# Attention value products issued as 64-row halves in two row tiles of TensorE

## The chip, the cores and the metric

One Trainium2 chip, all 8 of its cores, four on each die. Every core runs the same program on its own share of the work and writes its own 2,048 output rows; nothing is exchanged between cores during the run. The metric is the device time of the slowest core in microseconds (us). A core has five engines that run side by side and meet only at semaphores: TensorE (PE in the rows, its weight loads PEld), VectorE (DVE), ScalarE (ACT), GpSimd (POOL) and SyncE (SP), which here only starts transfers.

## What is computed

Two sequences of 8,192 tokens of width 1,024 go through a layer with pre-norm attention (16 heads of 64, rotary embedding) and a gated mixture of 8 low-rank experts:

```python
x = x + attn(layernorm(x)) ; x = x + ffn(layernorm(x))
# attn
qkv = (x @ w_qkv).reshape(B, L, 3, H, D).transpose(2, 0, 3, 1, 4)
q, k = rope(q), rope(k)
attn = softmax(einsum('bhqd,bhkd->bhqk', q, k) * D ** -0.5)
out = einsum('bhqk,bhkd->bhqd', attn, v)
return out.transpose(0, 2, 1, 3).reshape(B, L, C) @ w_proj + b_proj
```

## The kernel before

Each core has 2,048 queries and all 8,192 keys of its sequence. The heads are taken in 8 pairs (HP). A pair has 256 **steps** (STEPS): 4 chunks of 512 queries (NQC) times 64 key tiles of 128 keys (KT), so there are 2,048 steps (NIT). The step number is J, and kt is J modulo 64, its place in its chunk. One step is:

- **scores** (lines 811 and 814): for each of the two heads a product of a 64 x 128 key tile and 64 x 512 queries. The first head's operands are on partitions 0 to 63 and the second's on 64 to 127, so the two products are put in two row tiles of the array, (0, 0) and (64, 0). They write the two banks of one of two buffers S.
- **exp** (line 1746, ScalarE): all 128 x 1,024 scores of a step in one instruction, to one of four buffers PT in SBUF (128 keys x two heads x 512 queries, bf16). It also waits until the value products have left the buffer that it overwrites.
- **outputs**, the value products (line 831): for each head (`ab`) and each of four groups of 128 queries (`j`) one product over all 128 keys. The weights are a 128 x 128 piece of PT, the moving operand 128 x 65 of V (64 columns and one of ones for the softmax sum). Head 0 accumulates in bank OA[0], head 1 in OA[1], over the 64 steps of a chunk.
- **side work**: pieces of other work that the planner `side_blocks` spreads over the steps. K and Q are projections for the next pair of heads (line 694, 512 columns each), V projections of later values (line 1000, 256 columns each), C1 and C2 the class token's own attention (lines 843 and 850), NK and NQ norms (line 703), and in the last pair of heads the output projection and part of the experts (W, P, M, E, R and transposes). Of the 2,048 steps 166 outside of kt = 0 have no side work; 235 begin theirs with C2, NK, NQ or the like, products with 2 weight columns; the others begin with 128-column weights.

The order on TensorE is written out by hand. Step J issues the scores of step J + 2 (after a wait for the exp of step J), then the value products of step J, then the step's side work. At kt = 0 it issues no value products, and at kt = 1 those of two steps. In between, VectorE takes the finished chunk out of OA (`chunk_out`: two reciprocals, line 1325, and two products, line 1328) and gives the banks back by `o_free`; the value products of kt = 1 wait for it. VectorE in turn waits for the chunk's last value products by `o_done`.

TensorE has a list of steps before the loop too (normalised x turned, first projections, until 236 us) and after it (the last expert work), which the change does not touch.

Of the kernel before, what the change touches and what calls it, by code (L numbers as in the profile page):

```python
# [22 lines left out]
KT, NG = L // 128, L // 512  # L23
VW = 130
STEPS = NQC * KT
NIT = HP * STEPS
# [176 lines left out]
def build_fused():  # L203
# [22 lines left out]
    with contextlib.ExitStack() as top:  # L226
        def sem(name):
            return top.enter_context(nc.semaphore(name=name))

        def sems(name, n):  # L230
            return [sem(f"{name}{i}") for i in range(n)]
# [4 lines left out]
        d_cs0, nmr_done, part, table = (sem(n) for n in (  # L236
            "d_cs0", "nmr_done", "part", "table"))
# [4 lines left out]
        d_vo, d_vb = sems("d_vo", 2), sems("d_vb", 4)  # L242
# [19 lines left out]

        s_done, exp_done, o_done, recip, o_free = (sem(n) for n in (
            "s_done", "exp_done", "o_done", "recip", "o_free"))

        xr_done, xcb_done = sem("xr_done"), sem("xcb_done")
        t_tr, t_ev, p_mm, p_add = (sem(n) for n in (
# [8 lines left out]
        def T(*a):  # L276
            return top.enter_context(nc.sbuf_tensor(*a))
# [3 lines left out]
        PT = [T(f"PT{i}", [128, 1024], BF16) for i in range(4)]  # L281
# [38 lines left out]
        with contextlib.ExitStack() as p1:  # L320
            def T1(*a):
                return p1.enter_context(nc.sbuf_tensor(*a))
# [8 lines left out]
            Kb, Vb = [T1("Kb0", [128, L], BF16)], [T1("Vb0", [128, KT * VW], BF16)]  # L331
# [99 lines left out]
        def wait_pos(e, s, v):  # L431
            if v > 0:
                e.wait_ge(s, v)  # L433
# [248 lines left out]
        def tensor_program(e):  # L682
# [8 lines left out]
            def project(hp, kind, s, c):  # L691

                o = (0 if kind == "K" else C) + c * 128
                return e.matmul(bank(kind, hp, s)[:],  # L694
                                wkq_s[hp % 2][:, o:o + 128],
                                xg_of(hp, s)[:, c * 512:(c + 1) * 512],
                                start=(c == 0), stop=(c == CH - 1))
# [8 lines left out]
            def q0_project(hp, p, col, c):  # L706
                return e.matmul(p[:, col:col + 1],
                                wkq_s[hp % 2][:, C + c * 128:C + c * 128 + 128],
                                xln0[:, c:c + 1], start=(c == 0),
                                stop=(c == CH - 1), skip_group_check=True)  # L710
# [39 lines left out]
            for g in range(NG):  # L750
                evacuated(e, 4 * g + 4)
                block("K", 0, g)
                for c in range(CH):
                    i = project(0, "K", g, c)
                i.then_inc(pr_done, 1)
                if g < NQC:
                    block("Q", 0, g)
                    for c in range(CH):
                        i = project(0, "Q", g, c)
# [12 lines left out]
                if g == 7:  # L772
                    p = block("cls")
                    e.wait_ge(cls_row, 1)
                    for c in range(CH):
                        i = e.transpose(p[:, c:c + 1],
                                        g_s[0:1, c * 128:(c + 1) * 128],
                                        idf_s[0:1, 0:1])
                    i.then_inc(pr_done, 1)
                if g == 8:  # L780
                    p = block("q0", 0)
                    e.wait_ge(pr_free, BLK["cls",] + 1)
                    for c in range(CH):
                        i = q0_project(0, p, 64, c)
# [18 lines left out]
            def scores(J):  # L803
                h, r = divmod(J, STEPS)
                qc, kt = divmod(r, KT)
                if r == 0:
                    e.wait_ge(rope, 20 * (h + 1))
                wait_pos(e, exp_done, J - 1)
                s = S[J % 2]
                k, q = Kb[h % 2], Qb[h % 2]  # L810
                e.matmul(s[:, 0:512], k[0:64, kt * 128:(kt + 1) * 128],  # L811
                         q[0:64, qc * 512:(qc + 1) * 512], start=True,
                         stop=True, tile_position=(0, 0))
                e.matmul(s[:, 512:1024], k[64:128, kt * 128:(kt + 1) * 128],  # L814
                         q[64:128, qc * 512:(qc + 1) * 512], start=True,
                         stop=True, tile_position=(64, 0)).then_inc(s_done, 1)

            def outputs(J):


                h, r = divmod(J, STEPS)
                qc, kt = divmod(r, KT)
                if h and qc == 0 and kt % 16 == 0:
                    e.wait_ge(d_vb[kt // 16], 16 * h)
                if J >= NIT - 2:
                    e.wait_ge(exp_done, J + 1)
                if kt == 0:
                    wait_pos(e, o_free, 2 * (J // KT))
                for ab in range(2):
                    for j in range(4):  # L830
                        i = e.matmul(  # L831
                            OA[ab][:, j * 65:(j + 1) * 65],
                            PT[J % 4][:, ab * 512 + j * 128:
                                      ab * 512 + (j + 1) * 128],
                            Vb[h % 2][:, kt * VW + ab * 65:
                                      kt * VW + ab * 65 + 65],
                            start=(kt == 0 and j == 0), stop=(kt == KT - 1),
                            skip_group_check=True)
                i.then_inc(o_done, 1)

            def cls_scores(h, i, p, k):
                kt = 16 * i + k
# [188 lines left out]
            for J in range(NIT):  # L1031
                if J + 2 < NIT:
                    scores(J + 2)


                if J % KT == 1:
                    outputs(J - 1)
                if J % KT:
                    outputs(J)
                for name, lo, hi in SIDE[J]:  # L1040
                    side(name, lo, hi)


            def turn_late(kind, tt):
# [763 lines left out]
        blk.sync(sync_program)  # L1808
        blk.gpsimd(gpsimd_program)
        blk.tensor(tensor_program)  # L1810
        blk.vector(vector_program)
        blk.scalar(scalar_program)
# [30 lines left out]
def run_fused(x, wqkv, wproj, bproj, wr, aw, bw):  # L1843
    consts, cosF, sinF = host_consts()
    nc = build_fused()
    wkq = np.stack([np.concatenate(
        [chunked(wqkv[:, o + 128 * h:o + 128 * h + 128]) for o in (C, 0)], 1)
# [38 lines left out]
```

## Time and profile before

| | us |
|---|---|
| median of 3 runs | 2446.6 (2444.37 to 2499.75) |
| span of the profiled execution, slowest core (core 1) | 2446.8 |
| the other cores' spans in it | 2439.2 to 2443.7 |
| exp busy time, line 1746 | 2084.2 |
| all of ScalarE busy | 2301.2 (94%) |
| TensorE busy, matmuls | 2256.9 (92%) |
| value products busy, line 831 | 855.7 (16,384 of them) |
| score products busy, lines 811 and 814 | 778.4 and 795.2 (2,048 each) |
| granted TensorE clock | 0.992 of full speed, mean |

A busy time is a union, so overlapping instructions are counted once, while "mean ns of one" is the whole duration of one. Matmuls overlap heavily, and so do consecutive exps: what a step costs an engine is the distance from start to start. In the views in order of time, a row merges a run of like instructions, with its start, the time until the last one ends, and their count.

### The profile page before, as it was taken

The page shows a single profiled execution, that of the slowest core. Times are in us where ns is not written, and L with a number is a line of the kernel's source. Part 1 is how long each engine was busy: PE and PEld are TensorE (multiplying, and loading weights), DVE is VectorE, ACT ScalarE, POOL GpSimd, SP SyncE. Part 2 cuts the span into 40 slices and gives each one's busy share as a digit, 9 for nine tenths or more (in the row PEclk, how much of TensorE's full clock was granted, in tenths as well). Part 3 has the DMA queues.
Part 4 walks back from the last instruction along what each step waited for, and adds up shares of the span by engine and source line. Part 5 has one row for each costly group of instructions (what it writes and reads, how often), then busy time and mean ns, then how long its engine had stood idle before and what let it go on. Part 6 is the DMA issues. An engine that isn't in the chain of part 4 may idle for free.

```text
span 2446.8 us, 68126 instructions; the slowest of 8 cores (2439.2 to 2446.8 us)
## 1 busy us (share of the span) xinstructions
PE 2256.9 (92%) x25937; PEld 1135.4 (46%) x25937; DVE 752.4 (31%) x1701; ACT 2301.2 (94%) x2433; POOL 486.8 (20%) x395
## 2 busy tenths in 40 slices
PE   5998999999999999999999999999999889898998
PEld 2444444444444444444444444444444445444444
DVE  5885322223222322132222322232213212134425
ACT  6987999999999999999999999999999999998982
POOL 2221311122111211131112211121113113112020
PEclk9999999999999999999999999999999999999999
DMA  8997443334333433324332432333334432200012
GB/s 253 272 276 221 132 139 119 101 96 132 117 103 94 133 120 111 109 84 156 110 110 82 138 126 92 88 108 119 120 122 121 154 105 82 51 27 27 36 36 104
DMA packets 101073, 289.18 MB, mean 118 GB/s; under 512 B 26507, under 2 KB 34829, under 8 KB 83734
## 3 DMA queue, kind: packets, MB, share of 16 engines
q1 hardware_dynamic: 96438, 265.43, 33.6%
q0 software_dynamic: 4320, 19.40, 3.6%
q8 instruction: 216, 3.54, 0.6%
q14 instruction: 99, 0.81, 0.1%
HBM read 255.20 MB, written 40.08 MB: 121 GB/s over the span
## 4 chain that ended last, share of the span: by engine, by line
ACT 45%; PE 39%; issue 11%; DVE 2%; ACTq 1%; DMA 1%; SPq 0%; POOL 0%; DVEq 0%; POOLq 0%
ACT PT L1746 42%; PE O L831 12%; PE S L811 11%; PE PR L694 4%; PE VP L739 2%; PE PR L1000 2%; PE PR L850 1%; ACT PT L1639 1%; PE PR L884 1%; DMA x<-xb 1%; ACTq L433 1%; ACT xg L1663 1%; PE PR L703 1%; PE PTX L730 1%; DVE t L1204 1%
## 5 line engine op out<-in xcount | busy, mean ns | idle before, releaser
L1746 ACT ACTIVATE PT<-S,Mb 128x1024 bf16<-128x1024 f32 x2048 | 2084.2, 1173 | 35.9 <-PE S L814 31.6
L811 PE MATMUL S<-Qb,Kb 64*128 64x512 bf16 x2048 | 778.4, 380 | 110.3 <-ACT PT L1746 79.5
L831 PE MATMUL O<-Vb,PT 128*128 128x65 bf16 x16384 | 855.7, 195 | 3.5 <-DVE oqm L1328 2.5
L831 PEld LDWEIGHTS O<-Vb,PT 128*128 128x128 bf16 x16384 | 612.6, 98 | 463.9 <-issue 463.9
L814 PE MATMUL S<-Qb,Kb 64*128 64x512 bf16 x2048 | 795.2, 388 | 0.0
L598 POOL TENSOR_TENSOR t<-sh,sin 128x512 f32<-128x512 f32 x160 | 203.1, 1269 | 1491.0 <-DVE sh L1198 1469.2
L811 PEld LDWEIGHTS S<-Qb,Kb 64*128 64x128 bf16 x2048 | 189.4, 93 | 605.2 <-issue 585.1
L694 PE MATMUL PR<-xg,wkq 128*128 128x512 bf16 x1280 | 428.5, 383 | 1.8 <-ACT xg L1663 1.3
L1198 DVE LOAD_MASK_SELECT sh<-PR x160 | 2.2, 14 | 811.0 <-PE PR L694 802.4
L1000 PE MATMUL PR<-wp_s,xg 128*128 128x256 bf16 x1024 | 183.2, 272 | 16.1 <-DVE t L1204 15.8
L814 PEld LDWEIGHTS S<-Qb,Kb 64*128 64x128 bf16 x2048 | 189.7, 93 | 0.0
L603 POOL TENSOR_TENSOR Kb<-t 128x512 bf16<-128x512 f32 x128 | 162.2, 1267 | 26.7 <-POOL t L598 26.5
L1386 DVE CAST vst<-PR 128x256 bf16<-128x256 f32 x128 | 51.6, 424 | 330.5 <-PE PR L1000 330.5
L694 PEld LDWEIGHTS PR<-xg,wkq 128*128 128x128 bf16 x1280 | 109.7, 99 | 28.8 <-issue 14.5
L739 PE MATMUL VP<-wv_s,xg 128*128 128x512 bf16 x512 | 122.4, 382 | 0.0
L1198 DVE STREAM_SHUFFLE sh<-PR 128x512 f32<-128x512 f32 x160 | 117.6, 735 | 2.0 <-issue 0.7
L1204 DVE TENSOR_TENSOR t<-PR,cos 128x512 f32<-128x512 f32 x160 | 107.9, 674 | 1.4 <-DMA cos<-cosK 1.4
L1217 DVE TENSOR_REDUCE kn<-PR 2x1 f32<-2x512 f32 x128 | 85.7, 670 | 14.4 <-PE PR L703 13.8
L1147 DVE BATCH_NORM_STATS2 bnb<-x 128x6 f32<-128x512 f32 x128 | 81.3, 676 | 17.3 <-DMA x<-xb 17.3
L1000 PEld LDWEIGHTS PR<-wp_s,xg 128*128 128x128 bf16 x1024 | 74.7, 98 | 25.5 <-issue 19.7
L1211 DVE TENSOR_TENSOR sq<-Kb 128x512 bf16<-128x512 bf16 x128 | 77.5, 606 | 8.2 <-POOL Kb L603 7.9
L1639 ACT ACTIVATE PT<-x,nmr,rstd 128x1024 bf16<-128x1024 f32 x64 | 77.8, 1242 | 0.4 <-DVE nmr L1164 0.4
(172 smaller groups left out, 1167.2 us busy)
## 6 DMA issues: line engine op xcount, KB each, us to landing
xg<-xscr SPq DMA_DIRECT2D x112, 1024.0 KB, 6.1
x<-xb SPq DMA_DIRECT2D x64, 512.0 KB, 6.8
cos<-cosK SPq DMA_DIRECT2D x112, 256.0 KB, 5.5
sin<-sinK SPq DMA_DIRECT2D x112, 256.0 KB, 5.6
xscr<-xg SPq DMA_DIRECT2D x16, 1024.0 KB, 6.5
Vb<-vscr SPq DMA_DIRECT2D x28, 520.0 KB, 8.0
xres<-xb POOLq DMA_DIRECT2D x16, 512.0 KB, 3.9
out<-xp SPq DMA_DIRECT2D x16, 512.0 KB, 2.6
```

Of the source, the lines that this page charges most:

```text
L598: e.tensor_tensor(out=t2b[r % 2][:], in0=shb[r % 2][:], in1=sinb[n % 2][:], op=ALU.mult).then_inc(t2_done, 1)
L603: e.tensor_tensor(out=rope_dst(hp, kind, s), in0=t1b[r % 2][:], in1=t2b[r % 2][:], op=ALU.add).then_inc(rope, 1)
L694: return e.matmul(bank(kind, hp, s)[:], wkq_s[hp % 2][:, o:o + 128], xg_of(hp, s)[:, c * 512:(c + 1) * 512], start=(c == 0), stop=(c == CH ...
L739: i = e.matmul(VP[v % 4][:], xg_of(0, g)[:, c * 512 + tl * 128: c * 512 + tl * 128 + 128], wv_s[:, c * 512:c * 512 + 512], start=(c == 0), ...
L811: e.matmul(s[:, 0:512], k[0:64, kt * 128:(kt + 1) * 128], q[0:64, qc * 512:(qc + 1) * 512], start=True, stop=True, tile_position=(0, 0))
L814: e.matmul(s[:, 512:1024], k[64:128, kt * 128:(kt + 1) * 128], q[64:128, qc * 512:(qc + 1) * 512], start=True, stop=True, tile_position=(6 ...
L831: i = e.matmul(OA[ab][:, j * 65:(j + 1) * 65], PT[J % 4][:, ab * 512 + j * 128: ab * 512 + (j + 1) * 128], Vb[h % 2][:, kt * VW + ab * 65: ...
L1000: i = e.matmul(p[:, t * 256:t * 256 + 256], xg_of(h + 1, name[2])[:, o:o + 128], wv1[:, c * 512 + col:c * 512 + col + 256], start=(c == 0) ...
L1198: e.stream_shuffle(shb[r % 2][:], p[:], [i ^ 1 for i in range(32)]).then_inc(shuf, 1)
L1204: e.tensor_tensor(out=t1b[r % 2][:], in0=p[:], in1=cosb[n % 2][:], op=ALU.mult).then_inc(pr_free, 1)
L1639: e.activation(out=PT[w % 4][:], in_=x_t[w % 8][:], func=AF.Identity, bias=nmr[g % 2][:, tl:tl + 1], scale=rstd[g % 2][:, tl:tl + 1]).then ...
L1746: e.activation(out=PT[J % 4][:], in_=S[J % 2][:], func=AF.Exp, bias=Mb[h % 2][:, qc:qc + 1], scale=LAM).then_inc(exp_done, 1)
```

## The change

The value products of a step are cut in two along the keys: instead of 8 products over 128 rows there are 16 over 64 rows, which go to row tiles (0, 0) and (64, 0) as the scores do. A step's 16 half products are issued in two parts of 8. In part 0 of step J one head gets its upper half (keys 0 to 63) and the other head its lower half, alternating; in part 1 each head gets the half that is missing. Within a part the two row tiles so always write different banks, and which head begins changes with J. Part 1 is issued one step later, before part 0 of the next step; only at kt = 63 it stands at the end of its own step, after the side work. `o_done` is now raised by part 1, and a new semaphore `o_half` by part 0; part 1 waits for it.

```diff
+        o_half = sem("o_half")
...
-            def outputs(J):
+            def outputs(J, part):
...
-                if h and qc == 0 and kt % 16 == 0:
-                    e.wait_ge(d_vb[kt // 16], 16 * h)
-                if J >= NIT - 2:
-                    e.wait_ge(exp_done, J + 1)
-                if kt == 0:
-                    wait_pos(e, o_free, 2 * (J // KT))
-                for ab in range(2):
-                    for j in range(4):
+                if part == 0:
+                    if h and qc == 0 and kt % 16 == 0:
+                        e.wait_ge(d_vb[kt // 16], 16 * h)
+                    if J >= NIT - 2:
+                        e.wait_ge(exp_done, J + 1)
+                    if kt == 0:
+                        wait_pos(e, o_free, 2 * (J // KT))
+                else:
+                    e.wait_ge(o_half, J + 1)
+                for j in range(4):
+                    for half in range(2):
+                        ab = (J + part + half) % 2
+                        rows = slice(64 * half, 64 * half + 64)
                         i = e.matmul(
                             OA[ab][:, j * 65:(j + 1) * 65],
-                            PT[J % 4][:, ab * 512 + j * 128:
+                            PT[J % 4][rows, ab * 512 + j * 128:
                                       ab * 512 + (j + 1) * 128],
-                            Vb[h % 2][:, kt * VW + ab * 65:
+                            Vb[h % 2][rows, kt * VW + ab * 65:
                                       kt * VW + ab * 65 + 65],
-                            start=(kt == 0 and j == 0), stop=(kt == KT - 1),
+                            start=(kt == 0 and j == 0 and part == 0),
+                            stop=(kt == KT - 1 and part == 1),
+                            tile_position=(64 * half, 0),
                             skip_group_check=True)
-                i.then_inc(o_done, 1)
+                i.then_inc(o_done if part else o_half, 1)
...
-                if J % KT == 1:
-                    outputs(J - 1)
-                if J % KT:
-                    outputs(J)
+                kt = J % KT
+                if kt == 1:
+                    outputs(J - 1, 0)
+                if kt:
+                    outputs(J - 1, 1)
+                    outputs(J, 0)
                 for name, lo, hi in SIDE[J]:
                     side(name, lo, hi)
+                if kt == KT - 1:
+                    outputs(J, 1)
```

On TensorE, at the turn of a chunk (kt = 63, 0 and 1, and the step behind it), the instructions stood like this. L811 and L814 are the scores, L831 the value products, L694 side work of a projection:

```order
L811 MATMUL S<-Qb,Kb 128x512 [waits exp_done]
L814 MATMUL S<-Qb,Kb 128x512
L831 MATMUL O<-Vb,PT 128x65 x8
L694 MATMUL PR<-xg,wkq 128x512
L811 MATMUL S<-Qb,Kb 128x512 [waits exp_done]
L814 MATMUL S<-Qb,Kb 128x512
L694 MATMUL PR<-xg,wkq 128x512 x2
L811 MATMUL S<-Qb,Kb 128x512 [waits exp_done]
L814 MATMUL S<-Qb,Kb 128x512
L831 MATMUL O<-Vb,PT 128x65 [waits o_free]
L831 MATMUL O<-Vb,PT 128x65 x15
L694 MATMUL PR<-xg,wkq 128x512
```

And at the same place in the changed program, where the lines are 812, 815, 837 and 695 for the same work:

```order
L837 MATMUL O<-Vb,PT 128x65 [waits o_half]
L837 MATMUL O<-Vb,PT 128x65 x15
L695 MATMUL PR<-xg,wkq 128x512
L837 MATMUL O<-Vb,PT 128x65 [waits o_half]
L837 MATMUL O<-Vb,PT 128x65 x7
L812 MATMUL S<-Qb,Kb 128x512 [waits exp_done]
L815 MATMUL S<-Qb,Kb 128x512
L695 MATMUL PR<-xg,wkq 128x512 x2
L812 MATMUL S<-Qb,Kb 128x512 [waits exp_done]
L815 MATMUL S<-Qb,Kb 128x512
L837 MATMUL O<-Vb,PT 128x65 [waits o_free]
L837 MATMUL O<-Vb,PT 128x65 x7
```

The last 8 half products of a chunk now stand behind the side work of kt = 63, and they alone let VectorE begin. At kt = 1 the 8 that wait for `o_free` are followed by 16 more, the first of which waits for `o_half`:

```order
L837 MATMUL O<-Vb,PT 128x65 [waits o_half]
L837 MATMUL O<-Vb,PT 128x65 x15
L695 MATMUL PR<-xg,wkq 128x512
L812 MATMUL S<-Qb,Kb 128x512 [waits exp_done]
L815 MATMUL S<-Qb,Kb 128x512
```

In an ordinary step the 8 products between the scores and the side work have become 16 halves (8 of the step before, then 8 of this one), the first with a wait for `o_half`. Nothing moved on the other engines.

## Rows read from the trace of the kernel before

**Rows 1.** Spans and mean granted clock of cores and dies.
```profile
core 1: 2446.8 us, clock 0.992
...
die 0 (median of its cores): 2441.4 us, clock 0.994
die 1 (median of its cores): 2441.9 us, clock 0.994
```

**Rows 2.** The exp's line: duration ns min/median/max, first and last start us.
```profile
L1746 ACT ACTIVATE PT<-S,Mb x2048: 1090/1152/1319, 236.9 to 2371.1; 128x1024 bf16<-128x1024 f32 x187
```

**Rows 3.** Timeline of ScalarE from 322 us: start us, us until its end, count.
```profile
322.34 20.23 ACT L1746 ACTIVATE PT<-S,Mb 128x1024 bf16<-128x1024 f32 x20
```

**Rows 4.** The page's chain that ended last, shares of the span.
```profile
ACT 45%; PE 39%; issue 11%; DVE 2%; ACTq 1%; DMA 1%; SPq 0%; POOL 0%; DVEq 0%; POOLq 0%
ACT PT L1746 42%; PE O L831 12%; PE S L811 11%; PE PR L694 4%; PE VP L739 2%; PE PR L1000 2%; PE PR L850 1%; ACT PT L1639 1%; PE PR L884 1%; DMA x<-xb 1%; ACTq L433 1%; ACT xg L1663 1%; PE PR L703 1%; PE PTX L730 1%; DVE t L1204 1%
```

**Rows 5.** Timeline of TensorE's matmuls around a chunk's turn, 1098.2 to 1103.6 us.
```profile
1098.41 0.37 PE L811 MATMUL S<-Qb,Kb 64*128 64x512 bf16 x1
1098.41 0.39 PE L814 MATMUL S<-Qb,Kb 64*128 64x512 bf16 x1
1098.73 0.42 PE L831 MATMUL O<-Vb,PT 128*128 128x65 bf16 x8
1098.99 0.38 PE L694 MATMUL PR<-xg,wkq 128*128 128x512 bf16 x1
...
1099.74 0.60 PE L694 MATMUL PR<-xg,wkq 128*128 128x512 bf16 x2
...
1100.43 0.39 PE L814 MATMUL S<-Qb,Kb 64*128 64x512 bf16 x1
1100.81 0.65 PE L831 MATMUL O<-Vb,PT 128*128 128x65 bf16 x16
1101.29 0.38 PE L694 MATMUL PR<-xg,wkq 128*128 128x512 bf16 x1
1101.60 0.39 PE L811 MATMUL S<-Qb,Kb 64*128 64x512 bf16 x1
1101.61 0.39 PE L814 MATMUL S<-Qb,Kb 64*128 64x512 bf16 x1
1101.92 0.42 PE L831 MATMUL O<-Vb,PT 128*128 128x65 bf16 x8
1102.18 0.38 PE L694 MATMUL PR<-xg,wkq 128*128 128x512 bf16 x1
1102.49 0.39 PE L811 MATMUL S<-Qb,Kb 64*128 64x512 bf16 x1
```

**Rows 6.** Timeline of VectorE in the same stretch.
```profile
1099.33 0.18 DVE L1325 RECIPROCAL rc<-O 128x4 f32<-128x4 f32 x1 [0.38 <-PE O L831]
...
1100.23 0.42 DVE L1328 TENSOR_TENSOR oqm<-O,rc 128x256 bf16<-128x256 f32 x1
```

**Rows 7.** Timeline of TensorE, 1014.1 to 1017.2 us: side work with 2-column weights.
```profile
1014.18 0.39 PE L811 MATMUL S<-Qb,Kb 64*128 64x512 bf16 x1
...
1014.50 0.42 PE L831 MATMUL O<-Vb,PT 128*128 128x65 bf16 x8
1014.85 0.57 PE L850 MATMUL PR<-Vb,p 128*2 128x130 bf16 x7
1015.36 0.39 PE L811 MATMUL S<-Qb,Kb 64*128 64x512 bf16 x1
```

**Rows 8.** Timeline of TensorE, 389.3 to 392.8 us: products of 2 columns.
```profile
390.09 0.27 PE L843 MATMUL PR<-q0bd,Kb 128*128 128x2 bf16 x5
390.52 0.37 PE L811 MATMUL S<-Qb,Kb 64*128 64x512 bf16 x1 [0.16 <-ACT PT L1746]
390.53 0.39 PE L814 MATMUL S<-Qb,Kb 64*128 64x512 bf16 x1
```

**Rows 9.** Timeline of TensorE's weight loads, 389.3 to 391.0 us.
```profile
390.49 0.09 PEld L811 LDWEIGHTS S<-Qb,Kb 64*128 64x128 bf16 x1 [0.22 <-issue]
390.52 0.09 PEld L814 LDWEIGHTS S<-Qb,Kb 64*128 64x128 bf16 x1
```

## The prediction

> **What bounds the kernel now.** I began with the spans: core 1 is the slowest at 2446.8 us, and both dies have the same median and clock [rows 1], so one core can be read for all. That execution stands 0.2 us above the median of the runs, so the sum is made against 2446.8. A difference of about 2% (49 us) is what a measurement of this kernel can tell from none.
>
> Next the exp, which is the largest piece of ScalarE. Its first and last of 2,048 start at 236.9 and 2371.1 us [rows 2], so the loop takes 2134 us, 1.043 us a step. Where nothing disturbs it, 20 exps take 20.23 us to the end of the last; without that one's 1.15 us, 19 distances take 19.08, or 1.004 us each [rows 2, 3]. All 2,047 at that pace are 2055 us. **So ScalarE sets the loop's floor, and about 80 us is lost above it.** No work saved on TensorE can give back more than those 80 us. Some of them are ScalarE's own other work, and the rest is TensorE being late with the scores. The chain that ended last says the same: the exp has 42% of it, and value and score products have 12% and 11% [rows 4]. TensorE is on the path in roughly a third of the loop and off it in the rest.
>
> Then one step on TensorE, from start to start [rows 5], for a step with one projection as side work: scores at 1101.60, value products at 1101.92, projection at 1102.18, next scores at 1102.49. That is 0.32 + 0.26 + 0.31 = 0.89 us, 0.11 under the exp's 1.004; with two projections it is 0.22 more, 0.10 over. The balance is fine, and a tenth of a microsecond a step decides who is late.
>
> **The two switches in a step.** A 512-column product takes 0.22 us of the array (two of them 0.60, one 0.38) [rows 5], and the two score products run together. Yet the value products start 0.32 behind the scores, and scores start 0.31 behind a projection. So 0.10 us is lost each time the array goes from 64-row to 128-row tiles and 0.09 to 0.10 when it goes back, as if it had to run empty. The Trainium skill says the same (TensorEngine Tiling (Array Packing), Key Properties): changing the tiling mode drains the array. This speaks against the change as much as for it, because the side work stays at 128 rows.
>
> **The change, part by part.**
>
> *Scores to value products:* both at 64 rows now, so the 0.10 goes. *Value products to side work:* a new switch, +0.10, in the steps whose side work has 128-column weights, some 1,615. Net zero there. Where the side work has 2-column weights (235 steps), the side work already starts 0.35 behind the start of the value products instead of 0.26 [rows 5, 7]: that switch is paid for today, so these steps do get 0.10 shorter. In the 166 steps with no side work both switches go, but such a step needs only some 0.68 us, and TensorE waits for the exp in it; I count 2 us for all of them. Of the 235 I take a third, by TensorE's share of the path: 78 x 0.10 = **-8 us**. Together -10; the bounds are 0 and -(235 x 0.10 + 166 x 0.20) = -57.
>
> *The half products themselves:* 8 products take 0.26 us to the start of the side work, some 32 ns each [rows 5]. 16 halves cost the same if the two of a pair run side by side, because each row tile then has 8 products of 65 columns. The trace has no alternating stream of this length. From below, a pair cannot be faster than one product's 65 columns, which by the projection's 0.22 us for 512 columns are 28 ns: 8 x 3.5 = -0.03 us a step. From above there are two bounds. If the halves run one after the other at today's distance, +0.25 us a step. If weight load and product of each half keep the distance of products with 2 columns, (0.27 - 0.17) / 4 = 25 ns (0.17 is one such product: the row of 5 less four distances) [rows 8], it is 16 x 25 = 0.40 us, +0.15 a step. The nearest row is the score pair, which is the same form: weights of 64 x 128, two row tiles, two banks. There the second load follows the first after 0.03, and the second product starts 0.01 behind the first [rows 8, 9]: 0.04 us for both halves from the first load, with an empty pipe ahead. In a stream the loads lie under the products, as today. I take today's 32 ns per pair, **0 us**, with up to 36 ns as this case's own upper end. How steep this is: each nanosecond per pair is 8 ns a step, and in the third of the loop where TensorE is late 680 x 8 ns = 5.5 us.
>
> *The wait for `o_half` in an ordinary step:* part 0 of the step before was issued ahead of that step's side work and of this step's scores; it is long done. The wait takes TensorE's sequencer some time, under the 0.22 us that the scores occupy the array. Behind it stand the half products, the side work and the next scores, all of which would be late if that cover went; at the turn of a chunk it does.
>
> *The turn of a chunk* (31 times), read off the rows at 1098 to 1101.6 us [rows 5, 6]. Today: scores at 1098.41, value products from 1098.73, the last of them starting 1098.96; VectorE begins at 1099.33, its last product ends at 1100.65, and TensorE's value products, which could have followed the scores of 1100.43 at 1100.75, start at 1100.81. So this turn is already just on the path of VectorE. Changed: half products from 1098.63 to 1098.89, switch, projection from 1098.98, switch, 4 pairs from 1099.29, the last starting at 1099.40. That is **0.44 us later** into a chain without slack, so the first half products of the new chunk start at 1101.25. Then 4 pairs (0.13). Now the cover of the `o_half` wait is gone: the 8 just issued must end (a product lasts 0.19 from start to end, as 0.42 for 8 less 7 distances shows) and the semaphore must come through. For that I take 0.10, the exp's end to the scores that it releases: the wait costs about 0.25 after the 4 pairs. Then 8 pairs 0.26, switch 0.10, projection and switch 0.31: the next scores at 1102.30 instead of 1101.60, 0.70 late. ScalarE has at best 0.1 to 0.2 of scores in hand there, so each turn costs 0.5 to 0.7: 31 x 0.58 = **+18 us**. Bounds: 31 x 0.3 = 9 where the side work of kt = 63 is short or none, and 31 x 0.7 = 22. VectorE's own later work, 0.44 us later too, has time: it idles two thirds of the loop.
>
> Nothing moves on the DMA queues. Loads of V that wait for `o_done` start half a microsecond later, pairs of heads ahead of their use.
>
> **Sum:** -10 + 0 + 18 = +8 us. 2446.8 + 8 = **2455 us**.
>
> **Rivals.**
>
> *A. The second half queues behind the first's weight load* (25 ns each, +0.15 us a step). For: products with 2 columns never come closer than 25 ns though 2 columns are nothing. Against: the score pair, 0.01 apart. Price: a step now needs on average about 0.92 us of TensorE (0.32 scores, 0.26 value products, 0.10 switch, and 0.24 side work: 1,120 projections at 0.22, 1,024 of 256 columns at 0.11, the rest some 130 us). With 0.15 more it is 1.07, which is over 1.004, so TensorE becomes the bound: 2,047 x 1.07 = 2190 us if even, and with the 80 us of unevenness kept, 2270. That is +136: 2583 us. It decides from about 0.06 us a step, 39 ns a pair. The Trainium skill (TensorE: Matmul & The Clock Gate, Part 1, Wait — 56ns, not 53.3ns?) puts it so: start to start never drops below about 25 ns, however few columns. If that holds across tiles, it is this rival, 16 x 25 ns; the same page, Part 3, has products in different row tiles starting some 4 ns apart, which the score pair bears out.
>
> *B. The halves do not overlap at all* (+0.25 us): 1.17 a step, 2395 + 80, about +300 us, 2750. Against it again the score pair.
>
> *C. The switch is not saved* (the change doesn't do what it says): the distance from scores to value products stays at 0.32 and the one to the side work is added, +0.10 a step. By the same steepness, more as the late share grows from a third to some half: about +90, 2537 us. Against: both switches fit rows of one kind.
>
> *D. The turn is hidden*: -10 alone, 2437 us. Against: the 0.06 us stall in the rows.
>
> Faster by over 2% would need 49 of the 80 us, with the turns paid besides.
>
> **Chances.** The forecast 0.60, own range 2440 (28 ns a pair, less the drains) to 2482 (36 ns: +4.5 x 5.5 = +25). D 0.05, C 0.07, A and what lies between it and the forecast 0.16, B 0.10, faster by over 2% 0.02. The range reaches from D to a little over A, 2436 to 2600; outside are B and 0.06 of tails. Within 2%: forecast, D, and 0.01 of the ground between, 0.66. Slower: 0.32. Faster: 0.02.
>
> **What would show it.** In the changed trace the half products should start 0.22 behind the scores, 8 pairs should take 0.25 to 0.29, the side work should start 0.10 later than that, and a step with one projection should still take 0.89 to 0.92. At a turn, the half products that wait for `o_free` should be followed by a gap of some 0.25, and the scores after them be 0.7 later than the exp's pace. TensorE's idle time ahead of the scores should change little. The prediction is wrong if a pair takes 39 ns or more, or if there is a gap ahead of the half products in every step, which would be the `o_half` wait without cover.

## The result and the profile after

| | before | changed |
|---|---|---|
| median, us | 2446.4 | 2547.7 (2543.3 to 2550.7) |
| ratio | | 1.0415, 95% interval 1.0399 to 1.0430 |
| span of the profiled execution | 2446.8 | 2546.5 (core 7) |
| first exp to last, us | 236.9 to 2371.1 | 235.3 to 2470.4 |

The change costs 101 us, and all of it lies in the loop: 2235.1 us from the first exp's start to the last one's, against 2134.2. The first look, as before the change, is the list of cores (span and mean granted clock):

```profile
core 0: 2536.7 us, clock 0.981
core 1: 2526.5 us, clock 0.983
...
core 7: 2546.5 us, clock 0.977
```

Something is new in it: the cores of one execution differ by up to 20 us, where they differed by 8. The exp's own work is no longer; its durations in the view of its line are even a little shorter at the median:

```profile
L1758 ACT ACTIVATE PT<-S,Mb x2048: 1089/1128/1301, 235.3 to 2470.4; 128x1024 bf16<-128x1024 f32 x187
```

**An ordinary step is as forecast.** The order in time of TensorE's matmuls, here two steps of one and of two projections (L837 are the half products, L812 and L815 the scores):

```profile
1110.68 0.39 PE L815 MATMUL S<-Qb,Kb 64*128 64x512 bf16 x1
1110.91 0.41 PE L837 MATMUL O<-Vb,PT 64*128 64x65 bf16 x16
1111.25 0.39 PE L695 MATMUL PR<-xg,wkq 128*128 128x512 bf16 x1
1111.59 0.37 PE L812 MATMUL S<-Qb,Kb 64*128 64x512 bf16 x1
...
1111.80 0.42 PE L837 MATMUL O<-Vb,PT 64*128 64x65 bf16 x16
1112.15 0.60 PE L695 MATMUL PR<-xg,wkq 128*128 128x512 bf16 x2
1112.69 0.39 PE L812 MATMUL S<-Qb,Kb 64*128 64x512 bf16 x1
```

From scores to half products it is now 0.21 to 0.23 us instead of 0.32 [rows 5], from half products to side work 0.34 instead of 0.26, and the step with one projection takes 0.91 us, as the prediction said (0.89 to 0.92). The 16 halves take 0.41 to 0.42 us from the first start to the last end; less the 0.19 of the last one, 7 distances between pairs are left, a little over 30 ns each. The halves do run side by side.

**The lost time stands elsewhere.** The waits over the whole span (us in all, times, longest), before the change and after it:

```profile
ACT PT L1746 <- PE O L831: 0.5, 3, 0.2
PE O L831 <- issue: 0.2, 1, 0.2
```

```profile
ACT PT L1758 <- PE O L837: 73.0, 111, 2.7
PE O L837 <- issue: 63.6, 58, 3.5
```

"issue" is a wait for nothing that the profile shows. One of these 58 times, in the order in time of TensorE and then of ScalarE:

```profile
608.29 0.39 PE L815 MATMUL S<-Qb,Kb 64*128 64x512 bf16 x1
608.50 0.21 PE L837 MATMUL O<-Vb,PT 64*128 64x65 bf16 x2
610.75 0.39 PE L837 MATMUL O<-Vb,PT 64*128 64x65 bf16 x14 [2.04 <-issue]
611.07 0.50 PE L1008 MATMUL PR<-wp_s,xg 128*128 128x256 bf16 x3
611.50 0.60 PE L812 MATMUL S<-Qb,Kb 64*128 64x512 bf16 x1
```

```profile
606.00 4.16 ACT L1758 ACTIVATE PT<-S,Mb 128x1024 bf16<-128x1024 f32 x4
612.27 1.11 ACT L1758 ACTIVATE PT<-S,Mb 128x1024 bf16<-128x1024 f32 x1 [2.12 <-PE S L815]
```

TensorE stops in the middle of a run of 16 half products, between the second and the third, for two microseconds, and ScalarE runs dry behind it. No semaphore stands there. What does: counted in TensorE's instructions (weight loads, products and waits), these stops are 256 apart or multiples of it (their numbers leave the same remainder). I counted 87 such places on core 7 with over 0.2 us from start to start, 88 us together, and 60 of them have over 0.5 us. At the same numbers the kernel before has some 20 places a core with 6 us together, and on five of the six cores on which the count can be aligned (two have records missing) none over 0.5 us. The table of the transfer queues says what comes in portions of that size. Before, and after:

```profile
q8 instruction: 216, 3.54, 0.6%
```

```profile
q8 instruction: 352, 5.77, 0.9%
```

(packets, MB, share of the 16 engines.) The program itself is brought in by the DMA engines, in packets of 16 KB. The profile's page counts 68,126 instructions before and 102,942 after. The 34,816 more are 32,768 weight loads and products and 2,048 waits for `o_half`, and they come in 136 packets more: 256 instructions each, 64 bytes an instruction. TensorE goes through a block in about 6.6 us now (338 blocks in the 2235 us of the loop), against some 10.6. And the stretch before the stop at 608.5 us, by the windows view (PEclk is the granted clock, then the busy share of the DMA engines and GB/s):

```profile
606.00:608.00 2.00, 1.95 (x41) 1.28 (x39) 0.57 (x2) 2.00 (x4) 0.00 (x0) 1.00 0.95 245
608.00:610.00 2.00, 0.65 (x5) 0.34 (x5) 1.33 (x3) 2.00 (x3) 1.36 (x2) 1.00 1.08 321
610.00:612.00 2.00, 1.25 (x23) 0.70 (x24) 0.00 (x0) 0.15 (x1) 1.17 (x1) 0.88 0.95 337
```

The engines are full, with four loads of V of 520 KB. In this stretch the next block's packet starts 6.4 us after the block before it has begun; in the quiet stretch at 637 us it was 2.9. The stop ends 2.4 us after that packet's start, and this is so nearly everywhere: of the 60 stops over 0.5 us, 55 end 2.2 to 2.7 us after the start of their block's packet. With 6.4 us to a block (median), a packet is late when it starts some 4 us or more behind the block before. The median is 2.5 us, but 51 of the 338 start after more than 4.2. In the kernel before the packets start no sooner (core 1: median 3.4 us, at most 8.4), but a block lasts 10.5 us there.

What delays a packet is seen less directly. In the 8 us ahead of the block's packet a load of xg or V was issued for 49 of the 60 stops over 0.5 us and for 17 of the 27 shorter ones, against 79 of the 251 borders without a stop. The runs below test it.

Behind the stop the granted clock is at its lower level of 1.2 GHz from 611.5 us on (mean 0.88 in the last window), and the scores at 611.50 last 0.60 us instead of 0.37 to 0.39. Over the loop core 7 is at that level for 113 us, against 31 us for core 1 before the change.

The Trainium skill (Runtime: NRT & Kernel Launch, Instruction fetch mechanics) has the same picture: blocks of 16 KiB, 256 instructions, fetched by the sequencer's own DMA queue while the one before runs, the crossing mostly hidden. The trace agrees on the block; that the crossing is hidden held for the kernel before and not here.

**The turn of a chunk** is the other part, and as forecast. TensorE at 1140 us:

```profile
1140.54 0.39 PE L695 MATMUL PR<-xg,wkq 128*128 128x512 bf16 x1
1140.86 0.30 PE L837 MATMUL O<-Vb,PT 64*128 64x65 bf16 x8
...
1141.98 0.37 PE L812 MATMUL S<-Qb,Kb 64*128 64x512 bf16 x1
...
1142.81 0.87 PE L837 MATMUL O<-Vb,PT 64*128 64x65 bf16 x24 [0.44 <-DVE oqm L1340]
1143.61 0.39 PE L695 MATMUL PR<-xg,wkq 128*128 128x512 bf16 x1
1143.93 0.39 PE L812 MATMUL S<-Qb,Kb 64*128 64x512 bf16 x1
```

The last halves of the chunk stand behind the projection, VectorE is done later, and TensorE waits 0.44 us in view. The 24 halves take 0.80 to the side work, of which 12 pairs and a switch are 0.48; the rest is the wait for `o_half` without cover. From scores to scores it is 1.95 us here, against 1.18 [rows 5]. Over the 31 turns the step at kt = 1 is 0.69 us longer on average, 21 us in all (from the starts of the scores in both traces).

**The account.** Each distance from one exp's start to the next can be set against the same step's before the change, core 7 against core 1. Together they differ by 100.9 us:

| steps | count | longer by, us |
|---|---|---|
| the eight around each turn (kt = 62 to 5) | 249 | 28.4, of which 8.4 are stops |
| other steps with a stop, and the six behind each | 508 | 75.0 |
| others at the lower clock (or with a gap at a block border before) | 165 | 3.0 |
| the rest, undisturbed | 1,125 | -5.5 |

So the stops are about 83 of the 101 us, the turns 20, and the undisturbed steps are 5 ns shorter each.

### The profile page after: what moved, and what is told of

The parts are those of the page before. It is cut to its first block, busy times and chain, and to the rows that moved or that the text cites. A ratio compares the mean times of both kernels' runs of the same rounds, so it can differ in the third digit from the quotient of the medians.

```text
span 2546.5 us, 102942 instructions; the slowest of 8 cores (2526.5 to 2546.5 us)
## 1 busy us (share of the span) xinstructions
PE 2252.7 (88%) x42321; PEld 1373.2 (54%) x42321; DVE 754.9 (30%) x1701; ACT 2310.8 (91%) x2433; POOL 486.8 (19%) x395
## 4 chain that ended last, share of the span: by engine, by line
PE 55%; ACT 25%; issue 14%; DVE 4%; DMA 1%; ACTq 0%; DVEq 0%; SPq 0%; POOL 0%; POOLq 0%
ACT PT L1758 22%; PE S L812 16%; PE O L837 13%; PE PR L695 11%; PE PR L1008 4%; PE VP L740 2%; DVE t L1216 1%; ACT PT L1651 1%; PE PR L892 1%; DVE oqm L1340 1%; PE PR L858 1%; DMA x<-xb 1%; ACT xg L1675 1%; PE PR L704 1%; PE PR L922 1%
## 5 line engine op out<-in xcount | busy, mean ns | idle before, releaser
L837 PE MATMUL O<-Vb,PT 64*128 64x65 bf16 x32768 | 882.0, 192 | 85.4 <-issue 63.6
L837 PEld LDWEIGHTS O<-Vb,PT 64*128 64x128 bf16 x32768 | 833.8, 95 | 224.0 <-issue 128.3
L812 PE MATMUL S<-Qb,Kb 64*128 64x512 bf16 x2048 | 790.6, 386 | 117.3 <-ACT PT L1758 87.0
L815 PE MATMUL S<-Qb,Kb 64*128 64x512 bf16 x2048 | 805.2, 393 | 0.0
L812 PEld LDWEIGHTS S<-Qb,Kb 64*128 64x128 bf16 x2048 | 190.0, 93 | 603.1 <-issue 586.7
L695 PE MATMUL PR<-xg,wkq 128*128 128x512 bf16 x1280 | 441.4, 393 | 2.3 <-ACT xg L1675 1.3
L815 PEld LDWEIGHTS S<-Qb,Kb 64*128 64x128 bf16 x2048 | 189.8, 93 | 0.8 <-issue 0.6
L695 PEld LDWEIGHTS PR<-xg,wkq 128*128 128x128 bf16 x1280 | 104.2, 97 | 79.1 <-issue 18.3
```

Of the source, the lines that this page charges most:

```text
L695: return e.matmul(bank(kind, hp, s)[:], wkq_s[hp % 2][:, o:o + 128], xg_of(hp, s)[:, c * 512:(c + 1) * 512], start=(c == 0), stop=(c == CH ...
L812: e.matmul(s[:, 0:512], k[0:64, kt * 128:(kt + 1) * 128], q[0:64, qc * 512:(qc + 1) * 512], start=True, stop=True, tile_position=(0, 0))
L837: i = e.matmul(OA[ab][:, j * 65:(j + 1) * 65], PT[J % 4][rows, ab * 512 + j * 128: ab * 512 + (j + 1) * 128], Vb[h % 2][rows, kt * VW + ab ...
```

## The experiments

Two theories stood against each other. **F**: the instruction stream is late behind the data transfers. **R**: the half products, their tiles or the later `o_done` cost the time in some way that the step's rows don't show. A third, F2, was that the fetch is simply too slow for this rate, whatever else moves. All times are medians beside the kernel before on the same chip (2446.5 to 2448.1 us).

### A piece of each load of xg

This kernel leaves out seven eighths of every load of xg, so its projections are wrong.

```diff
-                e.dma_start(out=xg_of(n // NG, n % NG)[:], in_=xscr[n % NG]
-                            ).then_inc(d_xg[n % 3], 16)
+                e.dma_start(out=xg_of(n // NG, n % NG)[:, 0:512],
+                            in_=xscr[n % NG][:, 0:512]
+                            ).then_inc(d_xg[n % 3], 16)
```

> The changed kernel, but each of the 112 xg loads brings in an eighth of its 1 MB (the first 512 of 4,096 columns), so the projections work on stale data; every instruction of TensorE is as in the changed kernel. Theory F: with the data transfers short, the blocks of instructions arrive in time, the stops shrink from 87 to under 25, and the time goes to 2460 to 2485 us: before plus the price of the 31 turns (20 us). Rival R: unchanged, 2540 to 2550 us. Rival F2 (fetch is too slow for this rate, whatever else is in flight): unchanged as well, with the stops still there.

Measured: 2490.9 us, ratio 1.0183 (1.0167 to 1.0199), 57 us under the changed kernel. TensorE's instructions are the same, and on core 7 the stops are 31 with 28 us. The waits of this run:

```profile
ACT PT L1759 <- PE O L838: 40.8, 66, 2.0
PE O L838 <- issue: 19.6, 14, 4.3
```

R and F2 both said unchanged, so both fall for the larger part. The time is 6 us above the range given, and the stops are 31 and not under 25: loads of V, weights and tables are still in flight.

### The same bytes in pieces

```diff
+                for i in range(8):
+                    wait_pos(e, s_done, first_step(n) + i)
+                    c = slice(i * 512, i * 512 + 512)
+                    e.dma_start(out=xg_of(n // NG, n % NG)[:, c],
+                                in_=xscr[n % NG][:, c]
+                                ).then_inc(d_xg[n % 3], 16)
...
+                for i in range(4):
+                    wait_pos(e, s_done, first_step(n) + 9 + i)
+                    o = j * 2080 + i * 520
+                    e.dma_start(out=Vb[hp % 2][:, o:o + 520],
+                                in_=vscr[hp, :, o:o + 520]
+                                ).then_inc(d_vb[j], 16)
```

Here `first_step(n)` lies 13 below the number of the step that first uses the group.

> The changed kernel with the same bytes brought in, but each 1 MB xg load cut into 8 transfers issued one step apart, and each load of V into 4, the loads of V in four different groups of steps. Theory F: no block of instructions waits behind a megabyte, the stops shrink to under a third, and the time goes to 2460 to 2490 us. Rival F2 and rival R: within 10 us of 2547. If the new waits of the loads come too late, TensorE would wait for xg, which would be seen as projections waiting for a transfer.

Measured: 2484.6 us, ratio 1.0150 (1.0134 to 1.0166), 63 us under the changed kernel, with every byte brought in. On core 7 33 stops are left, 20 us: in time under the third that F had set, in number (33 of 87) a little over it. In the table of DMA issues (KB each, median us to landing), in the changed kernel and in this one, and in the waits of this one:

```profile
xg<-xscr SPq DMA_DIRECT2D x112, 1024.0 KB, 5.6
```

```profile
xg<-xscr SPq DMA_DIRECT2D x896, 128.0 KB, 2.6
Vb<-vscr SPq DMA_DIRECT2D x112, 130.0 KB, 3.0
```

```profile
ACT PT L1770 <- PE O L849: 40.5, 67, 1.4
PE O L849 <- issue: 9.5, 12, 1.8
```

A 1 MB load took 5.6 us to land, a piece takes 2.6, and the packets that start over 4.2 us behind the block before are 13 instead of 51. So it is the length of a burst that a block of instructions waits behind, not the sum of bytes. This is the strongest run for F, since TensorE's instructions are the same but for the counts that its waits for xg and V ask for.

### Fewer instructions

This kernel leaves out half of the value products (two of the four query groups, except at kt = 0), so its result is wrong and TensorE also has less work.

```diff
-                for j in range(4):
+                for j in range(0, 4, 2 if kt else 1):
```

> The changed kernel with the half products of two of the four query groups left out in every step but kt = 0, so TensorE has about as many instructions in a step as in the kernel before (8 loads and 8 products of values); row tiles, parts, waits and the turn are as in the change. Half the value products are not computed. Theory F (fetch): the stops between blocks fall to under 15 and the time to 2445 to 2465 us, as the turn still costs 20 us less what the shorter steps give back. Rival R (row tiles or the second part's lateness as such): stops of TensorE stay and the time is over 2500 us.

Measured: 2479.7 us, ratio 1.0138 (1.0121 to 1.0154). By the queue table it fetches 226 packets instead of 352, and gaps at block borders over 0.5 us, 60 in the changed kernel on core 7, are down to 2 to 4 on the six cores that could be aligned. The waits say that "issue" no longer holds up the half products, and that TensorE now waits for the exp:

```profile
PE S L812 <- ACT PT L1758: 306.2, 1070, 7.9
ACT PT L1758 <- PE O L837: 66.1, 141, 3.2
```

The time missed the expectation by 15 us, for a reason that I had not seen coming. The list of cores:

```profile
core 3: 2466.2 us, clock 0.955
core 4: 2477.2 us, clock 0.948
```

With so much waiting (306 us against 87 in the changed kernel) the granted clock is down to 0.95 on average: core 1 is at 1.2 GHz for 253 us of the loop, where it was 31 us in the kernel before. Set against the same steps of the kernel before, the loop is 30 us longer on average over six cores. Steps at the lower clock away from the turns are 31 us longer and the turns 22, and all other steps are 23 us shorter. So the lower clock accounts for the 15 us. As a test of the stops it is clear; as a measure of the turn it is not.

### The same instruction count without row tiles

```diff
+                        for lo, hi in ((0, 33), (33, 65)):
+                            i = e.matmul(
+                                OA[ab][:, j * 65 + lo:j * 65 + hi],
...
+                                Vb[h % 2][:, kt * VW + ab * 65 + lo:
+                                          kt * VW + ab * 65 + hi],
```

> The kernel before with each value product issued as two, of 33 and of 32 columns, over all 128 rows and with its own weight load: the same number of instructions in a step as the change, but no row tiles, no parts, no new wait and the old turn. It prices rival A of the prediction: 16 pairs of load and product at 25 ns make the value products 0.40 us instead of 0.26, +0.14 a step, which by the prediction's sum is 2570 to 2600 us. Theory F: stops between blocks of 256 instructions appear here too, at least 40 of them. If none appear, they belong to the row tiles.

Measured: 2678.3 us, ratio 1.0953 (1.0937 to 1.0968). The stops appear: 45 to 53 of them, 41 to 54 us, on the six cores on which I could align the count, with whole 128-row products and the old turn. So they belong to the number of instructions, and not to the row tiles. TensorE around 1101 us, with the products of 33 and 32 columns as L832:

```profile
1100.93 0.57 PE L832 MATMUL O<-Vb,PT 128*128 128x33 bf16 x16
1101.35 0.38 PE L1001 MATMUL PR<-wp_s,xg 128*128 128x256 bf16 x2
```

16 loads and products take 0.42 us, 26 ns each, against 0.26 for 8. That is rival A's cost a step, +0.16, as priced. Its time was priced too low, and missed the 2570 to 2600 us expected: 231 us, less some 48 of stops, is 183, where I had 136. Why is open.

### Whole products at the turn

```diff
+                if kt == 1:
+                    outputs_whole(J - 1)
+                    outputs_whole(J)
+                if kt > 2:
+                    outputs(J - 1, 1)
+                if 2 <= kt < KT - 1:
+                    outputs(J, 0)
+                if kt == KT - 1:
+                    outputs_whole(J)
```

> The changed kernel, but at the turn of a chunk (kt = 63, 0 and 1) the value products are whole ones of 128 rows, in the places of the kernel before; the other 61 steps keep the halves. The price of the turn in the prediction was 18 us, and the trace of the changed kernel has kt = 1 longer by 0.69 us, 21 us in all. So 2522 to 2532 us. If the later end of a chunk were what also delays the other steps, more than 40 us would come back.

Measured: 2541.6 us, ratio 1.0395 (1.0374 to 1.0416), only 6 us under the changed kernel, a miss. The stops hide the gain: they vary from core to core and from execution to execution, and the slowest core counts. Core 1 of this run has 99 us of stops in a span of 2539.3; core 7 of the changed kernel has 88 in 2546.5. With their stops taken off, the six cores that I could align lie at 2436 to 2444 us, against 2453 to 2463 for the same of the changed kernel: about 17 us. The next pair is cleaner.

### Both mendings, and the pieces on the kernel before

The first is the loads in pieces and the whole products at the turn together, the second the pieces alone on the kernel before.

> The changed kernel with both mendings: loads of xg and V in pieces one step apart, and whole products at the turn of a chunk. The two gains should add, since one is stops of fetch and the other the wait for VectorE: 2484.6 - 16 = 2468 us (16 is what the whole turn gave on cores compared after their stops are taken off). To be under 2446 the halves would have to give back 20 us of switches, of which the prediction had counted 10.

> The kernel before with the loads of xg and V in the same pieces. If the kernel before has stops of fetch of its own (some steps of it last 1.6 to 2.0 us with nothing to wait for in the profile), they shrink, and the time is 2435 to 2444 us. If it has none, 2445 to 2449 us. Over 2450 us would say that the many small transfers cost something themselves.

Measured: 2458.1 us, ratio 1.0051 (1.0036 to 1.0065), and 2451.1 us, ratio 1.0016 (1.0007 to 1.0026). The two mendings together take back 90 of the 101 us. That is 10 us better than the 2468 expected. The whole turn gives 26 us here, of which 5 to 7 are stops that went too (20 to 13 us on core 7, 5 less on average over six cores); so 19 to 21 for the turn. That agrees with the 18 forecast and the 21 in the trace. The pieces cost the kernel before 4 us, with an interval clear of no change: it has no such stops to lose, and it is over the 2450 us beyond which small transfers were to cost something themselves. So the gain of 63 above is no general virtue of small transfers.

### What the halves alone are worth

The first is the changed kernel with whole turns and an eighth of each load of xg; the second, its control, the kernel before with the same eighth. The edits stand above.

> The changed kernel with whole products at the turn of a chunk and with an eighth of each xg load, so that projections work on stale data. It has neither the price of the turn nor most of the stops between blocks. Against its control (the kernel before with an eighth of each xg load) it gives what the halves alone are worth: the prediction counted -10 us for the switches saved, bounds 0 and -57. So 2436 to 2448 us, and 5 to 12 us under the control plus the 10 to 15 us of stops that stay: about equal to the control. If a pair cost more than a whole product in the stream, it would be over the control by more than 15 us.

> The kernel before with an eighth of each xg load: the control of the run above. The kernel before has few stops, so 2438 to 2447 us. Under 2430 would say that xg in flight costs the kernel before too.

Measured: 2461.8 us, ratio 1.0071 (1.0043 to 1.0099), and 2445.3 us, ratio 0.9995 (0.9983 to 1.0006). The halves are 16 us over their control, while 11 to 22 us of stops are left in them. The control shows that xg in flight costs the kernel before nothing. I had set 2436 to 2448, so this missed.

The traces of the pair say by what. Set step against step as in the account above, each of the six cores against itself, the steps with a stop and the six behind each are 15 us longer (the mean of the cores) and the turns 3. The 1,509 undisturbed steps are 5 us shorter: 3.4 ns each, 3.2 to 3.6 on the six cores. Together that is 13 us, where the slowest cores differ by 16. The same measure between kernels with the same products (the kernel before, and the same with pieces or with an eighth) gives 0.3 and -0.2 ns, -1.4 to 0.9 on single cores. So the saved switches do give something back, about 7 us if all 2,047 steps were undisturbed, and the stops took it.

The stretch without loads is where the gain can be seen in the time (the edit of whole turns stands with this one):

```diff
+                if J < STEPS * (HP - 1):
+                    if kt == 1:
+                        outputs_whole(J - 1)
+                    if kt:
+                        outputs_whole(J)
+                    kt = -1
```

> Halves only in the 256 steps of the last pair of heads, with whole turns; all else is the kernel before, its products correct. That stretch has next to no loads of xg, cos and sin, so no stops are expected, and it is where TensorE is late most often (its steps reach 1.2 us). The switches saved there should give 1 to 4 us: 2443 to 2446 us, at the edge of what can be measured. If the halves cost stops even there, it is over 2450 us.

Measured: 2443.9 us, ratio 0.9987 (0.9975 to 0.9998): 3 us under the kernel before, 0.5 to 6 by the interval, so just clear of no change. A step of that stretch, with C2 ahead of an output projection as side work:

```profile
2150.21 0.39 PE L815 MATMUL S<-Qb,Kb 64*128 64x512 bf16 x1
2150.43 0.41 PE L837 MATMUL O<-Vb,PT 64*128 64x65 bf16 x16
2150.77 0.40 PE L881 MATMUL PR<-Vb,p 128*2 128x130 bf16 x4
```

Scores to side work with 2-column weights: 0.56 us, against 0.67 [rows 7]. So 0.11 us is saved in such a step. This is the one kernel with halves in the study that is faster than the kernel before, by 0.13%.

### Instructions that do nothing

```diff
+                for _ in range(17):
+                    e.nop()
```

> The kernel before, with 17 instructions that do nothing at the end of every step on TensorE: as many more instructions a step as the change adds, and no other difference. Theory F (instruction fetch: the trace of the changed kernel has 87 stops of TensorE, 88 us in all, each exactly between two blocks of 256 of its instructions, mostly while an xg load is in flight): the same kind of stop appears, 50 to 90 us of it, and the time goes to 2490 to 2530 us. Rival R (the half products themselves, their row tiles or the later o_done, cost the time): nothing appears, 2440 to 2450 us. If a no-op takes long on the sequencer, steps get longer evenly and not by stops of 0.5 us and more.

Measured: 3465.6 us, ratio 1.4185. It was meant as the direct test and was none. A no-op costs TensorE's queue about 29 ns beyond the idle time that it fills (1017 us over 17 x 2,048); a step takes 1.46 us in view (scores at 1100.14 and 1101.60 us), and a block of 256 instructions lasts 9.3 us, near the 10.5 of the kernel before. At the block borders of the six cores no gap is over 0.5 us. That is what F says of that rate, but R says it too.

## Why the prediction was wrong in its likeliest case

The measured 2547.7 us is inside the range of 2436 to 2600, on the side that had 0.32, and 93 us over the 2455 forecast. That it lies in the range is luck: the range reached so far for rivals whose mechanisms did not occur.

- **What bounds the kernel**: nothing measured speaks against it, but no run tests the 80 us that were the most to be had.
- **The two switches** held to 0.01 us, the one that goes and the one that comes. Their gain of 10 us was about right in size: the undisturbed steps are 3 to 5 ns shorter, 5 us in the 1,100 to 1,500 of them, and the last pair of heads alone gives 3 us. The bound of 57 was far off.
- **The half products**: a pair at 30 ns, forecast 32 with 28 and 36 as ends. The score pair was the right row to go by. The 25 ns of rival A were worked out in a circle (the 0.17 from the distances, the distance from the 0.17), but the column parts measured 26. Rival B's own terms give 341 us and not 300, and the edges of the forecast's own range (2440 and 2482) don't follow from 5.5 us a nanosecond, which gives 2433 and 2477. Rivals A and B fall on the 30 ns, and the column-part run shows that A's price is that of loads and products over all 128 rows.
- **The wait for `o_half`** costs nothing in an ordinary step and 0.3 us at a turn, as said.
- **The turn**: 18 us forecast, 19 to 21 by the pair of runs, 20 to 21 by the trace.
- **"Nothing moves on the DMA queues" is the step that failed.** It looked at the transfers that the kernel issues. The queue table of the page has one more row, and the change raises it from 216 to 352 packets. The sum priced 32,768 more instructions by what they cost in the array, and not by what it takes to bring them in. With a block every 6.6 us instead of every 10.6, a block whose packet starts 4 us or more after the block before began comes too late, and next to a megabyte of xg it does start so late. In place of the nothing in the sum the traces have about 83 of the 101 us.
- **Rival C** gave 2537 us, near the result, for a mechanism that the rows exclude: the switch is saved. **D** falls with the turn.
- **What would show it** spoke of a gap ahead of the half products in every step, or a slow pair. Neither is there. The gap stands wherever a block ends, mostly inside a run of them, in 1 step of 20 to 30.

Not settled: why with pieces or an eighth of the bytes some 20 us of stops stay. Loads of V, cos and sin are still brought in then, and no run took those away.

## What to carry to other kernels

Count the instructions that a change adds on TensorE, and set the time that 256 of them last against the longest burst of data transfers near them: here 10.6 us stood next to loads of 5.6 us without stops, and 6.6 us did not. The queue table's row for instructions is where the count can be read. If the engine then stops for nothing that the profile shows, number its instructions and see whether the stops are a block apart; cutting the bursts into pieces a step apart took back 63 of 101 us with no byte less. And where a dependent stage waits for the last piece of a chunk, moving that piece behind other work has its full price, even where the step as a whole is no longer.

## What had not been expected of the hardware

- TensorE's instruction stream shares the DMA engines with the data. Its 16 KB packet started 2.9 us after the start of the block before in a quiet stretch and 6.4 us next to 2 MB of loads, and TensorE stood still for 2.0 us. It went on 2.2 to 2.7 us after the start of the packet in 55 of 60 stops.
- Two half products in two row tiles take 30 ns a pair in a stream, with 64 x 128 weights each, where one whole product takes 32, and 16 products of 33 or 32 columns over all rows take 26 ns each.
- A no-op on TensorE's queue costs about 29 ns, nearly as much as a value product (32).
- Less work made a slower kernel than expected: with half the value products left out the mean granted clock was 0.95 instead of 0.98, behind 306 us of waiting.
